# Splitting the transposes of the probabilities in layer 1 into two row tiles, in groups of two heads

**Trace summary.** One profiled execution on the slowest core, in us unless ns is written; L12 is line 12 of the kernel. 1 busy time (PEld: TensorE's weight loads), 2 busy tenths in 40 slices (PEclk: granted clock), 3 DMA queues, 4 the chain that ended last, 5 costly groups with the idle time before them and its releaser, 6 DMA issues. The chain is left out here.

```text
span 4747.5 us, 149476 instructions
## 1 busy us (share of the span) xinstructions
PE 4524.4 (95%) x43063; PEld 3667.4 (77%) x43063; DVE 3871.7 (82%) x12844; ACT 3721.7 (78%) x11384; POOL 3618.2 (76%) x6054
## 2 busy tenths in 40 slices
PE   5567999999999999999999979999999999999999
PEld 1124777777777777777777768899888888988887
DVE  4443888889888998899888968888888888888887
ACT  2235888888888888888888868888888888888886
POOL 3443888888888888888888837777777777777776
PEclk8778999999999999999999989999999999999999
DMA  9996111111111111111111111111111111111111
GB/s 353 354 352 206 55 63 53 62 60 55 62 53 62 60 56 62 53 62 60 56 62 53 56 41 55 53 49 51 53 53 53 53 53 52 49 52 53 53 53 35
DMA packets 237486, 383.53 MB, mean 81 GB/s; under 512 B 18804, under 2 KB 156664, under 8 KB 225016
## 3 DMA queue, kind: packets, MB, share of 16 engines
q1 hardware_dynamic: 237304, 381.64, 23.7%
HBM read 309.22 MB, written 72.35 MB: 80 GB/s over the span
## 5 line engine op out<-in xcount | busy, mean ns | idle before, releaser
L1780 POOL TENSOR_SCALAR l_probs<-l_probs,l_inv 128x256 f32<-128x256 f32 x2048 | 941.8, 479 | 376.6 <-DVE l_inv L1677 376.6
L732 POOL TENSOR_SCALAR l_probs<-l_probs,l_inv 128x256 f32<-128x256 f32 x2048 | 936.8, 475 | 115.0 <-DVE l_inv L1159 114.7
L1059 ACT ACTIVATE l_probs<-l_probs,l_neg_max 128x256 f32<-128x256 f32 x2048 | 1014.5, 499 | 0.7 <-DVE l_neg_max L1151 0.3
L1578 ACT ACTIVATE l_probs<-bank,l_neg_max 128x256 f32<-128x256 f32 x2048 | 942.4, 476 | 46.2 <-DVE l_neg_max L1671 39.4
L1684 DVE TENSOR_TENSOR l_probs_t<-bank,bias 128x512 f32<-128x512 f32 x1024 | 669.7, 685 | 129.8 <-PE bank L1490 114.9
L1151 DVE CUSTOM_DVE_ANT_0 l_probs<-bank,bias 128x256 f32<-128x256 f32 x2048 | 743.1, 419 | 5.5 <-PE bank L897 4.0
L1671 DVE TENSOR_REDUCE l_neg_max<-bank 128x2 f32<-128x512 f32 x1024 | 674.6, 682 | 44.3 <-PE bank L1478 35.5
L950 PE MATMUL bank<-ident,l_probs 128*128 128x128 f32 x4096 | 615.8, 278 | 0.3 <-ACT l_probs_t L1098 0.3
L950 PEld LDWEIGHTS bank<-ident,l_probs 128*128 128x128 f32 x4096 | 468.0, 141 | 136.0 <-issue 50.0
L1490 PE MATMUL bank<-ident,l_probs 128*128 128x128 f32 x4096 | 561.1, 275 | 4.6 <-POOL l_probs L1780 3.2
L988 PE MATMUL bank<-l_probs_t,l_v 128*64 128x256 f32 x4096 | 498.5, 385 | 0.7 <-ACT l_probs_t L1098 0.7
(11 more groups left out here) (207 smaller groups left out, 13605.6 us busy)
## 6 DMA issues: line engine op xcount, KB each, us to landing
fp_x<-in_x_dram SPq DMA_DIRECT2D x32, 1024.0 KB, 6.1
fp_ln_w<-in_L_conv_ln_w_dram SPq DMA_DIRECT2D x32, 1024.0 KB, 8.1
fp_ln_b<-in_L_conv_ln_b_dram SPq DMA_DIRECT2D x32, 1024.0 KB, 10.6
l_x<-in_x_dram SPq DMA_DIRECT2D x128, 256.0 KB, 2.9
l_ln_w<-in_L_conv_ln_w_dram SPq DMA_DIRECT2D x128, 256.0 KB, 3.2
l_ln_b<-in_L_conv_ln_b_dram SPq DMA_DIRECT2D x128, 256.0 KB, 3.4
x<-l_y SPq DMA_DIRECT2D x128, 256.0 KB, 2.0
l_x<-x SPq DMA_DIRECT2D x128, 256.0 KB, 2.9
```

Source lines behind the costliest of these rows:

```text
L732: last = nc.gpsimd.tensor_scalar(probs[:, r, h, c], probs[:, r, h, c], inv[:, r, h, c:c + 1], 1.0, ALU.mult, ALU.mult)
L1059: last = nc.scalar.activation(probs[:, r, h, c], probs[:, r, h, c], ACT.Exp, bias=neg_max[:, r, h, c:c + 1], scale=-1.0, accum_out=total[: ...
L1578: last = nc.scalar.activation(probs[:, h, c], b_s[h % 4][:, c * W:(c + 1) * W], ACT.Exp, bias=neg_max[:, h, c:c + 1], accum_out=total[:, h ...
L1780: last = nc.gpsimd.tensor_scalar(probs[:, h, c], probs[:, h, c], inv[:, h, c:c + 1], 1.0, ALU.mult, ALU.mult)
```

**Old kernel.**

| what | value |
|---|---|
| time, median of 3 | 4741.86 us (4741.61 to 4747.02) |
| span of the profiled execution | 4747.5 us |
| PE busy over the span | 4524.4 us (95%) |
| PE weight load busy | 3667.4 us (77%) |
| DVE busy | 3871.7 us (82%) |
| ACT busy | 3721.7 us (78%) |
| POOL busy | 3618.2 us (76%) |
| granted TensorE clock, 3400 to 4600 us | 1.00 |

**Task.**

```python
x = _gn(x)                                   # group norm
gate = sigmoid(x @ gate_proj)
q, k, v = split(x @ qkv_proj, 3)
sim = einsum('nsqhc,nskhc->nshqk', q, k) * scale
sim = softmax(sim, axis=-1)
sim = sim + bias                             # bias is added AFTER the softmax, the same for all s
attend = einsum('nshqk,nskhc->nsqhc', sim, v) * gate
x = x_in + attend @ out_proj
```

**Patch.** Each 128x128 transpose becomes two with 64 queries on 64 partitions, one for each half of the array's rows, streaming a 64x64 identity. The first half of the queries goes to one bank and the second half to the other, for two heads at a time (a duo: 16 transposes), so that both banks belong to one duo. VectorE evicts and adds the bias once per bank (512 columns, in pieces of 64), twice for a duo, eight times a row as before. The bias is stored with the heads outermost, which touches its loading and its preparation. All engines take the heads in plain order, and the orders of work within a row on TensorE, ScalarE, VectorE and GpSimd are rearranged.

```diff
+HALF = P // 2
...
@@ -1297,12 +1298,7 @@
     UNROLL, BUFS = 4, 4
     AHEAD = 5
     QUADS = NH1 // 4
-    TURNS = (1, 2, 3, 0, 5, 4, 7, 6)
-    EXPS = (1, 2, 3, 0, 6, 5, 7, 4)
-    MAXIMA = (1, 2, 3, 0, 6, 7, 5, 4)
-    INVERSES = (1, 0, 2, 3, 6, 7, 5, 4)
-    DIVISIONS = (1, 2, 0, 3, 5, 4, 6, 7)
-    BIASED = (1, 2, 3, 0, 5, 4, 6, 7)
+    DUOS = NH1 // 2
     with ExitStack() as ctx:
         sem = lambda name: ctx.enter_context(nc.semaphore(f"l1_{name}"))
         sems = lambda name, n: [sem(f"{name}{i}") for i in range(n)]
...
@@ -1325,7 +1321,7 @@
         inv = sb("inv", [P, NH1, KC])
         by_channel = sb("by_channel", [P, 3, HC])
         b_xqv, b_kgo = m.psum[0], m.psum[1]
-        b_s, b_t = m.psum[2:6], m.psum[6:8]
+        b_s = m.psum[2:6]
         loaded = sems("loaded", BUFS)
         y_loaded, y_stored = sems("y_loaded", BUFS), sems("y_stored", BUFS)
         stat_mm, stat_ready, x_mm, x_whole, x_high, x_ready = (sem(n) for n in (
...
@@ -1339,9 +1335,9 @@
             "max_ready", "exp_ready", "inv_ready", "p_ready", "t_mm", "t_ready"))
         block = ctx.enter_context(nc.Block())
 
-        def count(s, h, order):
-
-            return NH1 * s + order.index(h) + 1
+        def count(s, h):
+
+            return NH1 * s + h + 1
 
         def rows(engine, row):
             over_rows(engine, C0, UNROLL, row, ahead=AHEAD, behind=1, ends=2)
...
@@ -1468,9 +1464,9 @@
                 pe.wait_ge(k_ready, s + 1)
                 for j in range(4):
                     if quad:
-                        pe.wait_ge(exp_ready, count(s, j, EXPS))
+                        pe.wait_ge(exp_ready, count(s, j))
                     else:
-                        wait(pe, exp_ready, count(s - 1, 4 + j, EXPS))
+                        wait(pe, exp_ready, count(s - 1, 4 + j))
                 for c in range(KC):
                     for a, b in ((0, 0), (0, 1), (1, 0)):
                         for j in range(4):
...
@@ -1479,16 +1475,19 @@
                                                     kk_[b][channels, k % 2, quad], start=a + b == 0, stop=a == 1, tile_position=(D1 * j, 0))
                 last.then_inc(s_mm[quad], 1)
 
-            def transposes(t, k, h):
-                s = UNROLL * t + k
-                pe.wait_ge(p_ready, count(s, h, DIVISIONS))
-                same = [g for g in TURNS if g % 2 == h % 2]
-                ahead = same[same.index(h) - 1]
-                wait(pe, t_ready, count(s if same.index(h) else s - 1, ahead, BIASED))
-                for kc in range(KC):
-                    for qc in range(KC):
-                        last = nc.tensor.transpose(b_t[h % 2][:, kc * W + qc * P:kc * W + (qc + 1) * P],
-                                                   probs[:, h, qc, kc * P:(kc + 1) * P], m.ident[:])
+            def transposes(t, k, duo):
+
+                s = UNROLL * t + k
+                pe.wait_ge(p_ready, count(s, 2 * duo + 1))
+                wait(pe, t_ready, NH1 * s + 2 * duo)
+                pe.nop(nofuse=True)
+                for h in (2 * duo, 2 * duo + 1):
+                    for kc in range(KC):
+                        for qc in range(KC):
+                            for half in range(2):
+                                queries = slice(half * HALF, (half + 1) * HALF)
+                                at = ((h % 2 * KC + kc) * KC + qc) * HALF
+                                last = nc.tensor.transpose(m.turned[:, half, at:at + HALF], probs[queries, h, qc, kc * P:(kc + 1) * P], m.ident[queries, queries])
                 last.then_inc(t_mm, 1)
 
             def attend(t, k):
...
@@ -1538,42 +1537,37 @@
                 if has(2):
                     keys(t, k + 2)
                 if has(0):
-                    transposes(t, k, 5)
-                    transposes(t, k, 4)
+                    transposes(t, k, 2)
                 if has(1):
                     scores(t, k + 1, 1)
                 if has(5):
                     turn(t, k + 5)
                 if has(0):
-                    transposes(t, k, 7)
-                    transposes(t, k, 6)
+                    transposes(t, k, 3)
                 if has(-1):
                     project_out(t, k - 1)
                 if has(2):
                     values(t, k + 2)
-                if has(1):
-                    transposes(t, k + 1, 1)
                 if has(0):
                     attend(t, k)
                 if has(2):
                     scores(t, k + 2, 0)
                 if has(1):
-                    transposes(t, k + 1, 2)
+                    transposes(t, k + 1, 0)
                 if has(2):
                     gates(t, k + 2)
                 if has(3):
                     queries(t, k + 3)
                 if has(1):
-                    transposes(t, k + 1, 3)
-                    transposes(t, k + 1, 0)
+                    transposes(t, k + 1, 1)
             rows(pe, row)
 
         @block.scalar
         def _(act):
             def exponents(t, k, h):
                 s = UNROLL * t + k
-                act.wait_ge(max_ready, count(s, h, MAXIMA))
-                wait(act, t_mm, count(s - 1, h, TURNS))
+                act.wait_ge(max_ready, count(s, h))
+                wait(act, t_mm, DUOS * (s - 1) + h // 2 + 1)
                 for c in range(KC):
                     last = nc.scalar.activation(probs[:, h, c], b_s[h % 4][:, c * W:(c + 1) * W], ACT.Exp, bias=neg_max[:, h, c:c + 1],
                                                 accum_out=total[:, h, c:c + 1])
...
@@ -1638,23 +1632,23 @@
                 if has(5):
                     group_norm(t, k + 5)
                 if has(1):
+                    exponents(t, k + 1, 4)
+                    exponents(t, k + 1, 5)
                     exponents(t, k + 1, 6)
-                    exponents(t, k + 1, 5)
                     exponents(t, k + 1, 7)
-                    exponents(t, k + 1, 4)
                 if has(2):
                     values_out(t, k + 2)
                 if has(0):
                     output_high(t, k)
                 if has(2):
+                    exponents(t, k + 2, 0)
                     exponents(t, k + 2, 1)
-                    exponents(t, k + 2, 2)
                     gates_out(t, k + 2)
                 if has(3):
                     queries_out(t, k + 3)
                 if has(2):
+                    exponents(t, k + 2, 2)
                     exponents(t, k + 2, 3)
-                    exponents(t, k + 2, 0)
                 if has(4):
                     x_high_part(t, k + 4)
                 if has(3):
...
@@ -1667,22 +1661,25 @@
             def maxima(t, k, h):
                 s = UNROLL * t + k
                 dve.wait_ge(s_mm[h // 4], s + 1)
-                wait(dve, exp_ready, count(s - 1, h, EXPS))
+                wait(dve, exp_ready, count(s - 1, h))
                 nc.vector.tensor_reduce(neg_max[:, h], b_s[h % 4][:].rearrange("p (a c) -> p a c", a=KC), AX.X, ALU.max, negate=True).then_inc(max_ready, 1)
 
             def inverse(t, k, h):
                 s = UNROLL * t + k
-                dve.wait_ge(exp_ready, count(s, h, EXPS))
-                wait(dve, p_ready, count(s - 1, h, DIVISIONS))
+                dve.wait_ge(exp_ready, count(s, h))
+                wait(dve, p_ready, count(s - 1, h))
                 nc.vector.reciprocal(inv[:, h], total[:, h]).then_inc(inv_ready, 1)
 
-            def biased_out(t, k, h):
-
-                s = UNROLL * t + k
-                dve.wait_ge(t_mm, count(s, h, TURNS))
+            def biased_out(t, k, duo):
+
+                s = UNROLL * t + k
+                dve.wait_ge(t_mm, DUOS * s + duo + 1)
                 wait(dve, av_mm, s - 1)
-                nc.vector.tensor_tensor(probs_t[:, k % 2, h], b_t[h % 2][:].rearrange("p (a c) -> p a c", a=KC), m.bias1[:, :, h],
-                                        ALU.add).then_inc(t_ready, 1)
+                heads = slice(2 * duo, 2 * duo + 2)
+                for half in range(2):
+                    of_half = lambda of: of.rearrange("p h a (c b j) -> p (h a c) b j", b=2, j=HALF)[:, :, half]
+                    nc.vector.tensor_tensor(of_half(probs_t[:, k % 2, heads]), m.turned[:, half].rearrange("p (x j) -> p x j", j=HALF),
+                                            of_half(m.bias1[:, heads]), ALU.add).then_inc(t_ready, 1)
 
             def queries_low(t, k):
                 dve.wait_ge(q_high, UNROLL * t + k + 1)
...
@@ -1712,48 +1709,42 @@
 
             def row(t, k, has):
                 if has(0):
-                    maxima(t, k, 4)
-                    inverse(t, k, 2)
-                    inverse(t, k, 3)
-                    biased_out(t, k, 1)
-                if has(-1):
-                    gated(t, k - 1)
-                if has(1):
-                    maxima(t, k + 1, 1)
-                if has(0):
-                    inverse(t, k, 6)
-                if has(1):
-                    maxima(t, k + 1, 2)
-                if has(0):
```

(105 more changed lines are left out.)

**After the run.** Slower: a run takes 11.9% more time than it did.

The changed kernel takes 5308.34 us (5304.36 to 5313.32) against 4741.86 us (4741.61 to 4747.02): 1.119 times the time before, 95% interval 1.1175 to 1.1207. Each time is the median of four executions. It is 566 us slower. Layer 0 is untouched, so all of it is layer 1: 4.4 us for each of its 128 rows.

What follows compares the result with a forecast made beforehand. TensorE sets the pace in layer 1; 1.6 us gained less 0.6 given back leaves it about 14.1 us a row. With VectorE's waits, 14.5 us held jointly: 0.6 x 128 = 75 us less, 4667 us, range 4585 to 4800.

Steps and rivals of the forecast that it cites:

- a row of 14.5 us: Layer 1: TensorE at about 14.1 us and VectorE at 12.5 us, held jointly, give 14.5 us a row, 75 us less in all.
- A pair of half transposes: TensorE, layer 1: a pair takes 0.055 to 0.06 us against 0.11 for a whole transpose, gaining 1.6 us a row.
- Six more changes of tiling: TensorE, layer 1: each change of array tiling costs some 0.1 us, about six more a row, 0.6 us given back.
- One pair of banks for a duo: Layer 1: transposes wait for both evictions, 1.29 us; VectorE idles about 0.8 us between evictions of duo 1 and duo 2.
- Idle time before gating: VectorE, layer 1: it idles again before gating, beside the about 0.8 us between the evictions of the duos.
- The way to the other side: TensorE, layer 1: 128-column loads take 0.11 us, nothing gained, tiling changes add 0.6 us a row: about 4820 us; slower 0.25.

**Why the prediction was wrong.**

The prediction was 4667 us, 75 us faster, from a row of 14.5 us instead of 15.1; measured were 5308 us, 566 us slower. The main cause of the outcome is a piece of work on GpSimd whose place in the order changed. The low part of a row's input was moved behind the low part of the keys and two divisions; ScalarE's group norm waits for it, and TensorE's matmuls for the values wait for the group norm, 2.2 us in every row; in some rows TensorE then runs at a lower clock for a while. With this piece alone put back ahead of them, the changed kernel went from 5308 to 4966 us, 342 of the 566. With this piece alone put behind the low part of the keys and two divisions in the old kernel, that one became 890 us slower.

Point by point:

1. The forecast held a row to 14.5 us, set by TensorE and VectorE jointly. This is the step that failed. The sum added work on two engines and named the waits between these two, and left out the orders on ScalarE and GpSimd, which the diff rearranges too. GpSimd was busy 76% of the span before, ScalarE 78%, and it was taken for granted that such engines only follow. The row of the changed kernel was 19.7 us, with VectorE busy for 12.5 us of it (764 us in 61 rows), as forecast. Busy time did not show this; the order of pieces on an engine with slack did. It could have been read from the diff and the code before: the group norm of row k+5 waits for the low part of row k+3, and the old order had that low part ready. In 1200 us of the old kernel ScalarE waited ahead of 79 group norms for TensorE (61.1 us in all) and for GpSimd ahead of none; in 1200 us of the changed one it waited 277.2 us for GpSimd ahead of 61.

2. The longer instruction stream was not in the sum. A row has 208 loads and 208 matmuls instead of 176 each, 1664 instructions in the loop of four rows instead of 1408, waits not counted. In 1200 us of layer 1 the old loop reads no instructions anew; the new one reads some nine packets in each pass, 4.2 MB more in all, and stops for 3 us at each back edge (the jump to the loop's start). With the low part first and two rows unrolled instead of four (832 instructions) traffic and wait are gone and the time falls from 4966 to 4856 us: 110 us of the 566. This holds the lower clock too, which was 0.96 with the stops and 1.00 without. The Trainium skill, page "Runtime: NRT & Kernel Launch", section "Instruction fetch mechanics", gives TensorE an instruction memory of 2048 instructions, refilled in blocks of 16 KiB, and says that a taken branch to a target out of its window has to fetch before it can go on. The trace agrees on the block (5.00 MB in 305 packets is 16.4 KB each) and on the stop at the branch; on a limit it shows only that 1408 loads and matmuls with their waits still fit and 1664 do not run without refilling.

3. A pair of half transposes was put at 0.055 to 0.06 us, which gains 1.6 us a row. The direction was right and the size was off. Measured in the changed kernel are 0.64 us for 16 tiles, 0.08 us a pair, against 0.11 for a whole transpose: 0.24 us for a duo, 1.0 us a row.

4. Six more changes of tiling were put at 0.6 us a row. Roughly right. Between two runs of projections a duo takes 0.84 us with the changes around it (in the changed kernel, from the start of one projection matmul to that of the next but one, less the 0.12 us that each takes: 4505.14 - 4504.06 - 0.24 = 0.84 us) where eight whole transposes took 0.88. Next to the scores, which have row tiles themselves, the split pays more: in the new order, behind a gap, the transposes of duo 2 up to the scores take 0.73 us split and 1.08 whole. In all the split is worth 57 us: with the low part first and no refilling the kernel took 4856 us split (two rows unrolled) and 4913 us whole (four rows unrolled). The Trainium skill, "TensorEngine Tiling (Array Packing)", section "Key Properties", says that a change of tiling mode drains TensorE; the trace agrees, with 0.2 us for a duo between projections.

5. One pair of banks for a duo was to make transposes wait for both evictions, and VectorE idle about 0.8 us between the evictions of duo 1 and duo 2. Right: with the low part first and two rows unrolled VectorE was idle for 0.85 us there in the row read, and TensorE waited 0.54 us a row ahead of duo 2. Idle time before gating was forecast too and is there (2.0 us a row on VectorE in the kernel with two rows unrolled), but the wait of TensorE near it was another one: attend waited for the residual, which in VectorE's new order stands behind two maxima. With the residual put ahead of them, the kernel took 4811 us instead of 4856, 45 us less.

6. The way to the other side that was named, weight loads as slow as 0.11 us that would make it 4820 us, did not happen. Sixteen half transposes, each with its load of 128 columns on 64 rows, take 0.64 us, 0.04 us each.

The account, by differences of runs: 342 us (low part late, with the clock), 110 (refilled instructions, with the clock) and 45 (residual late). The 69 us left are what the last kernel (low part first, two rows unrolled, residual early), at 4811 us, takes more than the 4742 us of the one before the change; against the 4746.6 us that the kernel before took when both were measured together they are 64, so the last two terms are known to some 7 us. No run tried what these 64 to 69 us are made of. By the trace of the last kernel TensorE is idle for 63.8 of 1200 us, 0.83 us in each of 77 rows, 106 us in 128 rows: 0.54 us a row ahead of duo 2 and 0.22 ahead of the scores are the waits with a name. Its records cover 1136.23 / 77 = 14.76 us a row against 15.09 before, 42 us less in 128 rows. The difference is 64 us. So the split did shorten TensorE's own work, and the waits of the new order took more than that back. A second pair of banks for the transposes is not to be had, since all eight are in use.

How much of the 566 us is the lower clock is an estimate from the same rows: TensorE's records cover 16.2 us a row in the changed kernel, at a mean clock of 0.94, and 14.8 in the last one, at 1.00. That is 1.4 us a row, about 180 us, spread over the first two terms: 1.0 us of it went when the low part was put first, the rest with the stops at the back edge.

**What to carry to other kernels.**

In a software pipeline with one fixed order on each engine, judge a reordering by the chains of waits it makes, not by busy time: for each piece that moved later on any engine, also one that is busy 75% of the time, ask who waits for it and whether that one feeds the engine that sets the pace. A single late piece can cost more than the whole change is meant to bring: here 342 us in one kernel and 890 in another, against the 75 us hoped for.

When a change makes more, smaller instructions, count the instructions in the loop; instruction traffic on the page that was not there before, with waits on nothing at the loop's back edge, was the sign here, and less unrolling the remedy.

Row tiles next to work in another tiling gave back much of what they gain (0.84 us a duo against 0.88 whole between projections, and less than 0.75 against more than 1.0 beside scores). To put all of them beside work that is tiled by rows was not tried.

**What the runs showed of the hardware that was not expected.**

- A loop of TensorE with 1664 loads and matmuls (and its waits) was read anew in each pass, some nine packets of 16.4 KB, with a stop of 3.0 to 3.6 us at the back edge; with 1408 it was not.
- Two row tiles of 64 rows with a 64-column stream in fp32 start every 0.04 us each, 0.08 us a pair, where a 128-column stream takes 0.11 us: halving the columns and running two side by side gave a factor of 1.4, not 2.
- After TensorE has been idle for 2.4 us in a row, the 32 matmuls of attend took 3.45 us instead of 1.93 in one row, with a granted clock of 0.91 over the 20 us around it, and 1.94 us in the row before, behind the same gap. What a short gap costs comes in part behind it, and not in every row.
